# Grouped-query cross attention on eight cores: ScalarE places part of the stacked keys, the second queries are copied sooner, and the first row maxima are turned into the row-score bank

## The chip, the cores and the metric

The kernel runs on the 8 cores of one Trainium2 chip, four on each die. Each core takes 512 query rows of one of four batch elements, with all 1024 context rows of it; no core waits for another. The metric is the device time of the slowest core in microseconds, as the median over runs.

## The reference

A cross attention with grouped keys, a residual and a layer norm, all in float32: 32 query heads, 8 key and value groups, head width 32, so each key group serves four heads. The mask is data; in these inputs it is zero everywhere.

```python
q = hidden_state @ Wq + bq                       # (4, 1024, 1024)
k = encoder_hidden_state @ Wk + bk               # (4, 1024, 256)
v = encoder_hidden_state @ Wv + bv
q = q.reshape(b, l, KVH, GROUPS, HD).transpose(0, 2, 3, 1, 4)
k = k.reshape(b, s, KVH, HD).transpose(0, 2, 1, 3)
scores = jnp.einsum('bkgld,bksd->bkgls', q, k) * scale + mask
attn = jax.nn.softmax(scores, axis=-1)
out = jnp.einsum('bkgls,bksd->bkgld', attn, v)
x = out.transpose(...).reshape(b, l, H) @ Wo + bo + hidden_state
return (x - mean(x)) * rsqrt(var(x) + EPS) * gamma + beta
```

## The kernel before

Every matmul operand is split into a high part (the value rounded for the fast float32 matmul) and a low part (what is left), and a product is three matmuls: high by high, high by low, low by high. Nothing is scheduled by a planner: each engine has its program written out by hand, and semaphores join them. A tile has a place in on-chip memory given in KB, and several tiles share a place one after the other.

**Stages.** First the key projection (L389, L393) with the first query projection in its middle (`q_terms(0, ...)`, L374), then the second query projection, then the values. The value stage makes eight tiles `t`, each of 24 matmuls (L436) in three parts of eight; after a part PE scores a query row block against the keys: a *row score* (`score_q`, L411, two matmuls into `sc_q[r % 2]`). VectorE takes the maximum of each row score (`maximum`, L818), 16 of them for a key group `x`: 4 row tiles by 4 heads. The value stage holds rows 0 to 15 of group 0 and rows 0 and 1 of group 1; with two parts of the third query projection (`q_terms(2, ...)`) come rows 2 to 6 of group 1. Then the rounds begin: for each key group the scores are made again with keys on the partitions (`score_k`, L464), this time less the maximum, exponentiated (L669), multiplied by the values (L475), while the row scores of the next group, the next query projection and GpSimd's sums (L742) go on beside them. At the end comes the output projection (L555) and the norm.

**What a score reads.** `q_stack[m % 3]` holds the queries of group `m` four heads wide: partitions 0 to 31 the high part, 32 to 63 the high part, 64 to 95 the low part, and two rows for the negative maximum. `k_stack` holds the keys of group `g` in the same way as high, low, high. Both are filled by SyncE's copies (`stack_q`: 12 of 64 KB; `stack_k`: three of 128 KB for each group), since the parts have to change partitions. SyncE issues all its copies from one queue in the order of its program, and waits there where the program waits.

**Shared places.** `wq_hi[1]` and `wq_lo[1]`, into which the third query weights are split, lie over `k_out_hi`, so ScalarE's `split_wq(2)` waits until everything has left `k_out_hi`. `junk[1]`, into which VectorE writes while it takes a maximum from row 13 on, lies over `k_out_lo`. `misc`, the right half of `out_misc`, takes the third query projection, and also the maxima of group 0, turned by PE (`turn_max`, L419), which ScalarE (`read_max`, L651) and VectorE (`low_max`, L825) read. So PE waits before `q_terms(2, 0)`:

```python
                if part == 0:
                    pe.wait_ge(wq_lo_done, m + 1)
                    if m == 2:
                        pe.wait_ge(max_ready, 1)
```

The maxima of the later groups are turned into `sc_q[1]`, and row 1 of the group scored then waits for them. `L448` is a small product that tells whether the mask is zero; it needs the mask sums, which ScalarE makes in eight pieces (`sum_mask`, L637).

Of the kernel before, what the change touches and what calls it, by code (L numbers as in the profile page):

```python
# [108 lines left out]
def cross_attention(nc, xT, x_rows, ctxT, mask, maskT, wq, wk, wv, bq, bk, bv, wo, bo, gamma, beta, identity, out):  # L109
# [3 lines left out]
    with ExitStack() as st:  # L113
# [93 lines left out]
        k_loaded = sems("k_loaded", 4)  # L207
# [19 lines left out]
        K_SETS = ((0, 1), (1, 4), (4, 6), (6, 8))  # L227
        K_SET_OF = [i for i, (a, b) in enumerate(K_SETS) for _ in range(a, b)]

# [32 lines left out]
        def _(sp):  # L262
# [60 lines left out]
            stack_k(0)  # L323
            load_wq(2)
            stack_k(1)
            load_mask(3)
            sp.wait_ge(wv_lo_done, 1)
            sp.wait_ge(k_out2, 4)
            stack_k(2)
            stack_k(3)  # L330
            stack_q(1)
            load_wq(3)
# [25 lines left out]
        def _(pe):  # L358
            def q_terms(m, part):
# [55 lines left out]
            def turn_max(x):  # L415
# [3 lines left out]
                nc.tensor.transpose(max_bank(x)[0:MAX_WIDE, 0:P], row_max[:, start:start + MAX_WIDE], ident[:]).then_inc(max_turned, 1)  # L419
# [9 lines left out]
            for t in range(ST):  # L429
# [5 lines left out]
                for n, (k, a, w) in enumerate(terms):  # L435
# [3 lines left out]
                    if n % CT == CT - 1:  # L439
                        score_rows("v", t, n // CT)  # L440
                    if t == ST - 1 and n == 2 * CT - 1:
                        pe.wait_ge(v_added, 6)
# [3 lines left out]
                        pe.wait_ge(ones_set, 1)  # L446
                        pe.wait_ge(mask_summed, NC * TT)
                        nc.tensor.matmul(out_ps[0:D, 0:TT * NC], ones[:], mask_abs[:], start=True, stop=True).then_inc(mask_met, 1)  # L448
# [137 lines left out]
        def _(act):  # L586
            def split_wq(m):
# [53 lines left out]
            q_out(1)  # L641
            sum_mask(1)
# [4 lines left out]
            def read_max(x):  # L647
# [3 lines left out]
                nc.scalar.activation(neg_max_t[max_rows(x), 0], max_bank(x)[max_rows(x), 0:P], ACT.Copy, scale=-1.0).then_inc(max_high, 1)  # L651
# [110 lines left out]
        def _(dve):  # L762
# [40 lines left out]
            def maximum(x, r):  # L803
# [8 lines left out]
                if (x, r) == (0, EARLY_ROWS + 1):  # L812
                    for i in range(2):
                        dve.wait_ge(k_loaded[i], 48 * (K_SETS[i][1] - K_SETS[i][0]))
# [7 lines left out]
            def low_max(x):  # L822

                dve.wait_ge(max_high, x + 1)
                nc.vector.scalar_tensor_tensor(neg_max_t[max_rows(x), 1], max_bank(x)[max_rows(x), 0:P], -1.0,  # L825
# [73 lines left out]

            low_max(0)  # L900
            dve.wait_ge(mask_met, 1)
            nc.vector.tensor_reduce(mask_sum[:], out_ps[0:D, 0:TT * NC], AX.X, ALU.add).then_inc(flag_step, 1)
            dve.wait_ge(flag_step, 1)
            nc.vector.tensor_scalar(flag[:], mask_sum[:], 0.0, None, ALU.not_equal).then_inc(flag_step, 2)
# [139 lines left out]
```

## Time and profile before

| | |
|---|---|
| median of 3 runs | 387.27 us (386.67 to 389.91) |
| the profiled execution's own time | 388.15 us |
| its span, slowest core (core 6) | 386.4 us |
| spans of the 8 cores | 380.3 to 386.4 us |
| PE, VectorE, ScalarE, GpSimd busy on core 6 | 93%, 77%, 51%, 58% of the span |

A span runs from a core's first instruction to its last; the execution's time is 1.75 us longer than the slowest span. Busy shares are averages over stages with different limits. In the profile SPq is the queue in which SyncE issues copies, PEld is PE's weight load, and a row's bracket tells how long the engine stood idle before the row and who ended it.

### The profile page before, as it was taken

Reading aid. Unit: us, or ns where it says so; the run is one execution under the profiler, and the core shown is the slowest. Engines: PE = TensorE matmul, PEld = TensorE weight load, DVE = VectorE, ACT = ScalarE, POOL = GpSimd, SP = SyncE. Lnnn points to the kernel's source line nnn. Section 1 sums busy time; section 2 is a strip of 40 time slices with the busy share of each in tenths; the row PEclk is TensorE's granted clock in tenths of the full one; section 3 lists DMA queues with packets and bytes.
Section 4 is the critical chain, followed back from the end, with each engine's and each line's share of the span. In section 5 each row is a group of like instructions: output and inputs, shape, how many; then the busy total and the mean of one; then the engine's idle time right before and its main releaser. Section 6 shows DMA issues by size and latency. Waiting matters only on the chain.

```text
span 386.4 us, 5135 instructions; the slowest of 8 cores (380.3 to 386.4 us)
## 1 busy us (share of the span) xinstructions
PE 360.9 (93%) x1826; PEld 221.5 (57%) x1826; DVE 297.0 (77%) x432; ACT 196.4 (51%) x356; POOL 224.2 (58%) x93
## 2 busy tenths in 40 slices
PE   2999999878989999999999999999899999999992
PEld 2868999655546546544654653654444343478881
DVE  2685589754867996998899799797797547994974
ACT  4666421103665665666666556556575796521000
POOL 0000700000599799799799979979968949960000
PEclk9999999869999999999999999999899999999997
DMA  6999698400130040032013003002495230000121
GB/s 191 281 296 313 191 233 199 117 3 2 35 104 0 4 134 2 3 75 64 1 37 102 0 6 79 2 2 68 113 293 209 71 150 0 2 0 2 55 109 54
DMA packets 16173, 34.78 MB, mean 90 GB/s; under 512 B 3472, under 2 KB 5008, under 8 KB 15888
## 3 DMA queue, kind: packets, MB, share of 16 engines
q1 hardware_dynamic: 16144, 34.42, 30.5%
q8 instruction: 14, 0.23, 0.3%
q14 instruction: 15, 0.12, 0.1%
HBM read 22.75 MB, written 2.10 MB: 64 GB/s over the span
## 4 chain that ended last, share of the span: by engine, by line
PE 58%; SPq 15%; DVE 15%; issue 6%; DMA 4%; ACT 1%; DVEq 0%
PE sc_k L464 12%; PE sc_q L411 12%; PE out_misc L475 11%; PE out_misc L374 8%; SPq L303 8%; DVE junk L818 5%; SPq L293 4%; PE sc_q L555 3%; DMA x_raw<-xT 3%; PE out_misc L555 3%; PE sc_k L555 3%; PE sc_q L389 2%; DMA q_stack<-q_out_lo 2%; DVE wo_hi L868 1%; PE out_misc L488 1%
## 5 line engine op out<-in xcount | busy, mean ns | idle before, releaser
L742 POOL TENSOR_TENSOR probs<-probs 128x1024 f32<-128x1024 f32 x84 | 204.8, 2458 | 79.5 <-PE out_misc L475 63.1
L818 DVE CUSTOM_DVE_ANT_0 junk<-sc_q,mask_q 128x1024 bf16<-128x1024 f32 x122 | 145.3, 1219 | 40.8 <-PE sc_q L411 38.0
L669 ACT ACTIVATE probs<-sc_k 128x512 f32<-128x512 f32 x236 | 128.4, 597 | 85.9 <-PE sc_k L464 85.5
L411 PE MATMUL sc_q<-k_stack,q_stack 96*128 96x512 f32 x256 | 79.7, 413 | 6.7 <-DMA q_stack<-q_out_lo 2.9
L464 PE MATMUL sc_k<-q_stack,k_stack 98*128 98x512 f32 x236 | 84.7, 435 | 1.0 <-ACT probs L669 1.0
L464 PEld LDWEIGHTS sc_k<-q_stack,k_stack 98*128 98x128 f32 x236 | 40.1, 190 | 61.7 <-ACT probs L669 54.9
L475 PE MATMUL out_misc<-probs,v_sb 128*32 128x512 f32 x512 | 68.8, 609 | 0.1
L411 PEld LDWEIGHTS sc_q<-k_stack,q_stack 96*128 96x128 f32 x256 | 47.3, 196 | 22.9 <-DVE row_max L818 7.3
L735 POOL MEMSET k_stack<- 2x8192 f32 x1 | 6.9, 6933 | 40.4 <-DVE wv_lo L796 40.4
L859 DVE TENSOR_TENSOR probs<-probs 128x1024 f32<-128x1024 f32 x14 | 25.0, 1822 | 5.0 <-PE out_misc L475 5.0
L475 PEld LDWEIGHTS out_misc<-probs,v_sb 128*32 128x32 f32 x512 | 10.1, 108 | 20.2 <-issue 19.7
L374 PE MATMUL out_misc<-x_hi,wq_hi 128*128 128x512 f32 x48 | 19.5, 405 | 1.8 <-DVE neg_max_t L825 1.8
L389 PE MATMUL sc_q<-ctx_hi,wk_hi 128*128 128x512 f32 x32 | 13.5, 421 | 7.3 <-ACT ctx_hi L620 7.3
L374 PE MATMUL out_misc<-x_lo,wq_hi 128*128 128x512 f32 x48 | 19.4, 405 | 0.0
L374 PE MATMUL out_misc<-x_hi,wq_lo 128*128 128x512 f32 x48 | 19.4, 404 | 0.0
L768 DVE TENSOR_TENSOR wq_lo<-wq_raw,wq_hi 128x1024 fp32r<-128x1024 f32 x8 | 16.6, 2072 | 2.1 <-ACT wq_hi L596 2.0
L596 ACT ACTIVATE wq_hi<-wq_raw 128x1024 fp32r<-128x1024 f32 x8 | 8.5, 1060 | 17.6 <-DMA k_stack<-k_out_hi 15.6
L729 ACT ACTIVATE std<-mv,eps 128x1 f32<-128x1 f32 x4 | 1.2, 296 | 31.2 <-DVE mv L968 31.2
L790 DVE TENSOR_TENSOR ctx_lo<-ctx_raw,ctx_hi 128x512 fp32r<-128x512 f32 x16 | 10.8, 691 | 6.5 <-ACT ctx_hi L620 6.5
L555 PE MATMUL sc_q<-over_probs,k_stack 128*128 128x512 f32 x60 | 14.1, 392 | 0.3 <-DVE over_probs L875 0.3
L620 ACT ACTIVATE ctx_hi<-ctx_raw 128x512 fp32r<-128x512 f32 x16 | 10.1, 632 | 7.3 <-DMA ctx_raw<-ctxT 6.9
L389 PE MATMUL sc_q<-ctx_hi,wk_lo 128*128 128x512 f32 x32 | 13.2, 412 | 0.0
(113 smaller groups left out, 469.8 us busy)
## 6 DMA issues: line engine op xcount, KB each, us to landing
ctx_raw<-ctxT SPq DMA_DIRECT2D x16, 256.0 KB, 9.0
wq_raw<-wq SPq DMA_DIRECT2D x8, 512.0 KB, 3.7
q_stack<-q_out_hi SPq DMA_DIRECT2D x64, 64.0 KB, 2.0
wo_raw<-wo SPq DMA_DIRECT2D x8, 512.0 KB, 9.5
x_raw<-xT SPq DMA_DIRECT2D x4, 512.0 KB, 10.0
mask_q<-mask SPq DMA_DIRECT2D x4, 512.0 KB, 12.1
q_stack<-q_out_lo SPq DMA_DIRECT2D x32, 64.0 KB, 2.0
k_stack<-k_out_hi SPq DMA_DIRECT2D x16, 128.0 KB, 3.4
```

Of the source, the lines that this page charges most:

```text
L303: sp.dma_start(f32(q_stack[m % 3][row * D:(row + 1) * D, h]), f32(part[h * D:(h + 1) * D])).then_inc(q_loaded[m % 3], 16)
L374: last = nc.tensor.matmul(q_bank(m), (wq_hi, wq_lo)[w][wq_slot(m)][:, k], a[:, k], start=n == 0, stop=n == len(terms) - 1)
L389: nc.tensor.matmul(bank[2 * m + f], w[:, k, m * P:(m + 1) * P], ctx_hi[:, k, keys], start=k == 0 and n == 0, stop=False)
L411: last = nc.tensor.matmul(sc_q[r % 2][:, f * CH:(f + 1) * CH], q_stack[x % 3][0:R3, h, t * P:(t + 1) * P], k_stack[0:R3, x, f * CH:(f + 1) ...
L464: nc.tensor.matmul(k_bank(x, s, h), k_stack[0:R, x, s * P:(s + 1) * P], q_stack[x % 3][0:R, h], start=True, stop=True).then_inc(k_scored, 1)
L475: last = nc.tensor.matmul(out_ps[h * D:(h + 1) * D], v_sb[:, s, x * D:(x + 1) * D], probs[:, s, h], start=s == 0, stop=s == ST - 1, tile_p ...
L555: last = nc.tensor.matmul(tiles[t][:, cols], o_split[:, g, a, rows], (wo_first, wo_second)[w][g][:, cols], start=g == 0 and i == 0, stop=g ...
L669: nc.scalar.activation(probs[:, s, h], k_bank(x, s, h), ACT.Exp).then_inc(exp_done, 1)
L742: nc.gpsimd.tensor_tensor(flat(to)[:, cols], flat(tile)[:, cols], flat(to)[:, cols], ALU.add).then_inc(key_added, 1)
L768: nc.vector.tensor_tensor(wq_lo[wq_slot(m)][:], wq_raw[:], f32(wq_hi[wq_slot(m)][:]), ALU.subtract).then_inc(wq_lo_done, 1)
L818: nc.vector.tensor_tensor_reduce(out=(early_junk if early and r % 2 else junk[r % 2])[:], in0=sc_q[r % 2][:], in1=mask_q[:, t], scale=1.0, ...
L859: nc.vector.tensor_tensor(flat(ST - 1)[:, cols], flat(ST - 2)[:, cols], flat(ST - 1)[:, cols], ALU.add).then_inc(pair_added, 1)
```

## The change

It does four things.

1. **Keys.** The copies of the high parts of groups 4 to 7 (eight of 128 KB) are gone from SyncE. ScalarE writes them instead, with eight ACTIVATEs of 32x1024 after `q_out(1)` and ahead of `sum_mask(1)`. The low parts of groups 1 and 5, 2 and 6, 3 and 7 go in one copy of 256 KB each. SyncE issues 13 copies for the keys where it issued 24.
2. **Order of SyncE.** Keys of groups 0 and 1, `load_mask(3)`, then the second queries (`stack_q(1)`), then the high parts of groups 2 and 3 and the low parts that are left.
3. **Maxima of group 0.** They are turned into `sc_q[1]`. PE's third query projection no longer waits for `max_ready`; row 1 of group 1 does. `low_max(0)` comes before the last `v_sb` and row 1's maximum on VectorE.
4. **Mask product.** L448 comes eight value matmuls earlier on PE, and VectorE reduces it right behind `low_max(0)`.

Every row score stays where it was among PE's matmuls.

```diff
-            def stack_k(i):
-
-                first, end = K_SETS[i]
-                for g in range(first, end):
-                    at = g * D % P
-                    for row, part in enumerate((k_out_hi, k_out_lo, k_out_hi)):
-                        sp.dma_start(f32(k_stack[row * D:(row + 1) * D, g]), f32(part[at:at + D, g * D // P])).then_inc(k_loaded[i], 16)
+            def stack_k_hi(g):
+
+                at = g * D % P
+                for row in (0, 2):
+                    sp.dma_start(f32(k_stack[row * D:(row + 1) * D, g]), f32(k_out_hi[at:at + D, 0])).then_inc(k_hi_loaded[g], 16)
+
+            def stack_k_lo(i):
+
+                first, halves = K_LO_SETS[i][0], len(K_LO_SETS[i])
+                at, m = first * D % P, first * D // P
+                to = k_stack[D:2 * D, first:first + 4 * halves - 3:4]
+                sp.dma_start(f32(to), f32(k_out_lo[at:at + D, m:m + halves])).then_inc(k_lo_loaded[i], 16)
...
                     pe.wait_ge(wq_lo_done, m + 1)
-                    if m == 2:
-                        pe.wait_ge(max_ready, 1)
-                    elif m > 2:
+                    if m > 2:
...
-                elif r == 1 and x > 1:
+                elif r == 1 and x > 0:
                     pe.wait_ge(max_ready, x)
...
             q_out(1)
+            act.wait_ge(k_out1, 4)
+            act.wait_ge(wv_lo_done, 1)
+            for g in range(4, NX):
+                at = g * D % P
+                for row in (0, 2):
+                    nc.scalar.activation(k_stack[row * D:(row + 1) * D, g], f32(k_out_hi[at:at + D, 1]), ACT.Copy).then_inc(k_placed, 1)
             sum_mask(1)
...
             for t in range(ST):
                 rows("v", t, 0)
                 rows("v", t, 1)
+                if t == ST - 1:
+                    low_max(0)
+                    dve.wait_ge(mask_met, 1)
+                    nc.vector.tensor_reduce(mask_sum[:], out_ps[0:D, 0:TT * NC], AX.X, ALU.add).then_inc(flag_step, 1)
                 dve.wait_ge(v_projected, t + 1)
```

SyncE's queue between the first queries' copies and the third weight load's successor, before (`q_stack_61` is the tile of the second queries):

```order
L265 DMA wq_raw<-wq 128x1024 [waits wq_lo_done]
...
L313 DMA mask_q<-mask 128x1024
L293 DMA k_stack<-k_out_hi 32x1024 [waits k_out2,wv_lo_done]
L293 DMA k_stack<-k_out_lo 32x1024
L293 DMA k_stack<-k_out_hi 32x1024 x2
...
L303 DMA q_stack_61<-q_out_hi 32x512 [waits q_out2]
L303 DMA q_stack_61<-q_out_hi 32x512 x7
L303 DMA q_stack_61<-q_out_lo 32x512 x4
L265 DMA wq_raw<-wq 128x1024 [waits wq_lo_done]
```

The same stretch now:

```order
L261 DMA wq_raw<-wq 128x1024 [waits wq_lo_done]
L287 DMA k_stack<-k_out_hi 32x1024 [waits k_out2,wv_lo_done]
L287 DMA k_stack<-k_out_hi 32x1024
L294 DMA k_stack<-k_out_lo 32x2x1024
L314 DMA mask_q<-mask 128x1024
L304 DMA q_stack_61<-q_out_hi 32x512 [waits q_out2]
L304 DMA q_stack_61<-q_out_hi 32x512 x7
L304 DMA q_stack_61<-q_out_lo 32x512 x4
L287 DMA k_stack<-k_out_hi 32x1024 x4
L294 DMA k_stack<-k_out_lo 32x2x1024 x2
L294 DMA k_stack<-k_out_lo 32x1024
```

The second queries moved from behind all key copies to behind those of groups 0 and 1.

PE at the end of the value stage, before (`q_stack_61` again for rows of group 1):

```order
L411 MATMUL sc_q<-k_stack,q_stack_61 128x512 [waits q_maxed,k_loaded1,q_loaded1]
...
L419 MATMUL out_misc<-ident,row_max 80x128 [waits consts_in,q_maxed,consts_set,v_added]
L448 MATMUL out_misc<-mask_abs,ones 32x8 [waits mask_summed,ones_set]
...
L411 MATMUL sc_q<-k_stack,q_stack_61 128x512 [waits q_maxed]
...
L374 MATMUL out_misc<-x_hi,wq_hi_83 128x512 [waits max_ready,wq_lo_done]
```

And now:

```order
L452 MATMUL out_misc<-mask_abs,ones 32x8 [waits mask_summed,ones_set,v_added]
...
L418 MATMUL sc_q<-k_stack,q_stack_61 128x512 [waits k_hi_loaded1,q_maxed,k_lo_loaded1,q_loaded1]
...
L426 MATMUL sc_q<-ident,row_max 80x128 [waits q_maxed,consts_in,consts_set]
...
L418 MATMUL sc_q<-k_stack,q_stack_61 128x512 [waits q_maxed,max_ready]
...
L377 MATMUL out_misc<-x_hi,wq_hi_83 128x512 [waits wq_lo_done]
```

The wait for `max_ready` moved from the query projection to the row score ahead of it, and the mask product moved ahead of row 0 of group 1.

VectorE at the same place, before:

```order
L818 ISA junk_77,row_max<-sc_q,mask_q 128x1024 [waits q_scored]
L818 ISA row_max 128x1
L825 SCALAR_TENSOR_TENSOR neg_max_t<-out_misc,neg_max_t 16x128 [waits max_high]
L902 TENSOR_REDUCE mask_sum<-out_misc 32x1 [waits mask_met]
L904 TENSOR_SCALAR flag<-mask_sum 32x1 [waits flag_step]
```

And now:

```order
L840 SCALAR_TENSOR_TENSOR neg_max_t<-sc_q,neg_max_t 16x128 [waits max_high]
L912 TENSOR_REDUCE mask_sum<-out_misc 32x1 [waits mask_met]
L914 TENSOR_TENSOR v_sb<-sc_k,bv_r 128x256 [waits v_projected]
L833 ISA junk_77,row_max<-sc_q,mask_q 128x1024 [waits q_scored]
L833 ISA row_max 128x1
L919 TENSOR_SCALAR flag<-mask_sum 32x1 [waits flag_step]
```

`low_max(0)` and the mask's reduction moved ahead of the last value tile and of row 1's maximum.

## Rows read from the trace of the kernel before

**Rows 1.** The page, part 4: shares of the chain that ended last.

```profile
PE 58%; SPq 15%; DVE 15%; issue 6%; DMA 4%; ACT 1%; DVEq 0%
```

**Rows 2.** Cores: span and mean granted clock.

```profile
core 2: 380.3 us, clock 0.997
...
core 6: 386.4 us, clock 0.977
```

**Rows 3.** Windows of core 6: us, busy PE, PEld, DVE, ACT, POOL, PEclk, DMA share, GB/s.

```profile
40.00:60.00 20.00, 20.00 (x143) 18.78 (x142) 13.51 (x23) 5.58 (x15) 6.93 (x1) 1.00 0.82 204
...
84.00:88.00 4.00, 3.38 (x8) 2.48 (x8) 3.22 (x6) 0.00 (x0) 0.00 (x0) 0.50 0.01 2
```

**Rows 4.** Timeline of core 6, PE: start, us, engine, line, what.

```profile
49.79 0.63 PE L411 MATMUL sc_q<-k_stack,q_stack 96*128 96x512 f32 x2
...
71.54 0.63 PE L411 MATMUL sc_q<-k_stack,q_stack 96*128 96x512 f32 x2
74.88 1.05 PE L411 MATMUL sc_q<-k_stack,q_stack 96*128 96x512 f32 x2 [1.76 <-DMA q_stack<-q_out_lo]
...
80.71 0.47 PE L374 MATMUL out_misc<-x_hi,wq_hi 128*128 128x512 f32 x1 [1.76 <-DVE neg_max_t L825]
...
89.55 0.63 PE L464 MATMUL sc_k<-q_stack,k_stack 98*128 98x512 f32 x2
```

**Rows 5.** Timeline of core 6, SyncE's queue of copies.

```profile
45.92 0.55 SPq L293 DMA_DIRECT2D k_stack<-k_out_hi  x1
...
64.03 0.59 SPq L293 DMA_DIRECT2D k_stack<-k_out_hi  x1
64.67 6.22 SPq L303 DMA_DIRECT2D q_stack<-q_out_hi  x8
70.92 2.49 SPq L303 DMA_DIRECT2D q_stack<-q_out_lo  x4
```

**Rows 6.** Timeline of core 2, PE, from row 15 on.

```profile
72.25 0.63 PE L411 MATMUL sc_q<-k_stack,q_stack 96*128 96x512 f32 x2
...
74.58 0.28 PE L419 MATMUL out_misc<-ident,row_max 128*80 128x128 f32 x1 [0.28 <-DVE row_max L818]
...
78.38 0.47 PE L374 MATMUL out_misc<-x_hi,wq_hi 128*128 128x512 f32 x1 [1.76 <-DVE neg_max_t L825]
...
81.95 0.73 PE L411 MATMUL sc_q<-k_stack,q_stack 96*128 96x512 f32 x2 [1.01 <-DVE row_max L818]
...
84.86 0.63 PE L464 MATMUL sc_k<-q_stack,k_stack 98*128 98x512 f32 x2
```

**Rows 7.** Timeline of core 2, VectorE.

```profile
68.30 1.22 DVE L768 TENSOR_TENSOR wq_lo<-wq_raw,wq_hi 128x1024 fp32r<-128x1024 f32 x1 [1.11 <-ACT wq_hi L596]
...
74.48 1.23 DVE L818 CUSTOM_DVE_ANT_0 junk<-sc_q,mask_q 128x1024 bf16<-128x1024 f32 x1
...
76.81 1.23 DVE L818 CUSTOM_DVE_ANT_0 junk<-sc_q,mask_q 128x1024 bf16<-128x1024 f32 x1 [0.20 <-PE sc_q L411]
...
77.96 0.27 DVE L825 SCALAR_TENSOR_TENSOR neg_max_t<-out_misc,neg_max_t 16x128 fp32r<-16x128 f32 x1
```

**Rows 8.** Copies of core 6, 44 to 76 us: count, size, median us to landing.

```profile
k_stack<-k_out_hi SPq DMA_DIRECT2D x16, 128.0 KB, 3.4
```

**Rows 9.** Timeline of core 6, ScalarE.

```profile
36.44 1.92 ACT L624 ACTIVATE wv_hi<-wv_raw 128x2048 fp32r<-128x2048 f32 x1 [1.38 <-DMA wv_raw<-wv]
...
47.30 0.69 ACT L604 ACTIVATE q_out_hi<-sc_k,bq_c 128x512 fp32r<-128x512 f32 x1 [4.96 <-DMA q_stack<-q_out_lo]
...
50.20 0.63 ACT L637 ACTIVATE mask_junk<-mask_q 128x512 bf16<-128x512 f32 x1
...
66.48 1.06 ACT L596 ACTIVATE wq_hi<-wq_raw 128x1024 fp32r<-128x1024 f32 x1 [15.56 <-DMA k_stack<-k_out_hi]
...
76.18 0.27 ACT L651 ACTIVATE neg_max_t<-out_misc 16x128 fp32r<-16x128 f32 x1 [7.27 <-PE out_misc L419]
```

**Rows 10.** Timeline of core 6, VectorE.

```profile
67.58 1.23 DVE L768 TENSOR_TENSOR wq_lo<-wq_raw,wq_hi 128x1024 fp32r<-128x1024 f32 x1
```

More of the change, by code:

```diff
@@ L226, in cross_attention @@
         ALL_ROWS = NX * ROWS
-        K_SETS = ((0, 1), (1, 4), (4, 6), (6, 8))
-        K_SET_OF = [i for i, (a, b) in enumerate(K_SETS) for _ in range(a, b)]
+        K_LO_SETS = ((0,), (1, 5), (2, 6), (3, 7), (4,))
+        K_LO_SET_OF = {g: i for i, groups in enumerate(K_LO_SETS) for g in groups}
         sum_parts = lambda x: (ST - 1,) if ADDS[x] > CHAINS[x] else (ST - 1, *range(CHAINS[x] + 1, ST - 2), CHAINS[x])
@@ L322, in _ @@
             sp.wait_ge(k_out2, 2)
-            stack_k(0)
+            stack_k_hi(0)
+            stack_k_lo(0)
             load_wq(2)
-            stack_k(1)
-            load_mask(3)
             sp.wait_ge(wv_lo_done, 1)
             sp.wait_ge(k_out2, 4)
-            stack_k(2)
-            stack_k(3)
+            stack_k_hi(1)
+            stack_k_lo(1)
+            load_mask(3)
             stack_q(1)
+            for i in range(2, 4):
+                stack_k_hi(i)
+            for i in range(2, 5):
+                stack_k_lo(i)
             load_wq(3)
@@ L418, in turn_max @@
                 start = x % 2 * ROWS
-                nc.tensor.transpose(max_bank(x)[0:MAX_WIDE, 0:P], row_max[:, start:start + MAX_WIDE], ident[:]).then_inc(max_turned, 1)
+                nc.tensor.transpose(sc_q[1][0:MAX_WIDE, 0:P], row_max[:, start:start + MAX_WIDE], ident[:]).then_inc(max_turned, 1)
             def score_rows(*place):
@@ L440, in _ @@
                         score_rows("v", t, n // CT)
+                    if t == ST - 1 and n == CT - 1:
+                        pe.wait_ge(v_added, 6)
+                        pe.wait_ge(ones_set, 1)
+                        pe.wait_ge(mask_summed, NC * TT)
+                        nc.tensor.matmul(out_ps[0:D, 0:TT * NC], ones[:], mask_abs[:], start=True, stop=True).then_inc(mask_met, 1)
                     if t == ST - 1 and n == 2 * CT - 1:
-                        pe.wait_ge(v_added, 6)
                         pe.wait_ge(consts_set, 2)
@@ L591, in split_wq @@
                 elif m == 2:
-                    for i, (first, end) in enumerate(K_SETS):
-                        act.wait_ge(k_loaded[i], 48 * (end - first))
+                    for loaded in k_hi_loaded:
+                        act.wait_ge(loaded, 32)
+                    act.wait_ge(k_placed, 8)
                 else:
@@ L650, in read_max @@
                     act.wait_ge(nm_loaded[(x - 2) % 3], ring(x - 2, 3, 32))
-                nc.scalar.activation(neg_max_t[max_rows(x), 0], max_bank(x)[max_rows(x), 0:P], ACT.Copy, scale=-1.0).then_inc(max_high, 1)
+                nc.scalar.activation(neg_max_t[max_rows(x), 0], sc_q[1][max_rows(x), 0:P], ACT.Copy, scale=-1.0).then_inc(max_high, 1)
             def load_mask(n):
@@ L812, in maximum @@
                 if (x, r) == (0, EARLY_ROWS + 1):
-                    for i in range(2):
-                        dve.wait_ge(k_loaded[i], 48 * (K_SETS[i][1] - K_SETS[i][0]))
+                    for i in range(4):
+                        dve.wait_ge(k_lo_loaded[i], 16)
                 if x >= 2 and r == 0:
@@ L824, in low_max @@
                 dve.wait_ge(max_high, x + 1)
-                nc.vector.scalar_tensor_tensor(neg_max_t[max_rows(x), 1], max_bank(x)[max_rows(x), 0:P], -1.0,
+                nc.vector.scalar_tensor_tensor(neg_max_t[max_rows(x), 1], sc_q[1][max_rows(x), 0:P], -1.0,
                                                f32(neg_max_t[max_rows(x), 0]), ALU.mult, ALU.subtract).then_inc(max_ready, 1)
```

18 lines of the change are left out of this document (7 added, 11 removed).

## The prediction, made before the result was known

> **What bounds the kernel now.** I read the chain of work first. PE holds 58% of it, which is no surprise for an engine that is busy nearly all the time, but SPq, the queue in which SyncE issues its copies, holds 15% [rows 1]. A queue that moves no data itself should not stand there, so I looked for the place where PE hangs on it. Next the cores: the time is that of the slowest, core 6 with 386.4 us, while core 2 needs 380.3 us, and the granted clock is 0.977 on the one and 0.997 on the other [rows 2]. The windows of core 6 show where the two part. From 40 to 60 us PE is busy all 20.00 us at clock 1.00, the upper level of 2.4 GHz; from 84 to 88 the clock is 0.50, the lower one of 1.2 GHz, and PE is busy 3.38 of 4 us at work that is stretched by it [rows 3].
>
> What the engines do there is in the timelines. I number the row scores: row 0 of key group 0 is PE's first L411 (49.79 us on core 6), row 15 its sixteenth (71.54), and the stage ends with the first L464 (89.55), where the rounds begin [rows 4]. In between PE stops twice. Row 0 of group 1 reads the second queries, and PE waited 1.76 us for their copy until 74.88. Then the third query projection (L374) waited 1.76 us for `low_max(0)` until 80.71, because the maxima were turned into the bank in which it accumulates. The copy is late because of its place in the queue: SP's 24 key copies, a weight load and a mask load take it from 45.92 to 64.62, and only then come the 12 query copies, the last issued at 73.41 [rows 5].
>
> Core 2 shows the same stage without the first stop and with matmuls of full speed: row 15 at 72.25, L374 at 78.38 after the same 1.76 us, L464 at 84.86 [rows 6]. Here row 15 is late for another reason: VectorE stood 1.11 us before `wq_lo` for ScalarE's `wq_hi` [rows 7], which waits until all key copies have left `k_out_hi`.
>
> From the first L464 on, the cores are alike: 386.4 - 89.55 = 296.85 us on core 6 and 380.3 - 84.86 = 295.4 us on core 2; the other six have 295.4 to 296.9 as well. A core that starts its rounds later ends later by the same amount, so what is won ahead of them should be kept.
>
> **The queue.** After the change the first key copies are as many as before (three), so row 0 stays at 49.79. Eight issues, not 26, then stand before the second queries. At (64.62 - 45.92) / 26 = 0.72 us each they begin at 51.7, take 8.7 us as now (6.22 and 2.49), and end at 60.4. With 2 us to landing, or 3.4 as the key copies have in the crowded stretch [rows 8], they are there by 64; PE asks at 73.2, one row spacing (21.75 / 15 = 1.45 us) and the mask product of 0.2 us after row 15. The 1.76 us are gone with 9 us to spare. Four copies of high parts follow, issued by 63.3. `wq_hi` needs them: 65.2 with the 1.86 us that lay between the last issue and `wq_hi` before (64.62 to 66.48 [rows 5, 9]), 66.7 with 3.4. VectorE started `wq_lo` at 67.58 without having waited [rows 10], so `wq_hi` should start by 66.4: a cost of 0 to 0.3 us here. I take 0, since a third of the key copies' bytes is gone. The low parts of groups 2 and 3 come after, issued by 65 and landed by 68.4; the row maximum that overwrites their source starts at 69.9 on VectorE (67.58 + 1.23 + 1.15). The fourth weight load now stands behind all that in the same place and is issued when `wq_lo` is done, at 68.9, where today it follows the query copies at 73.4. `load_mask(3)` moves up to 51.
>
> **The placements.** Eight ACTIVATEs of 32x1024 go in front of ScalarE's mask sums. The trace has none of that shape. The bounds are 16x128 with 0.27 us and 128x2048 with 1.92 us; I take 128x1024, 1.06 us, for its equal row length [rows 9]. They start at 48.0, when the second queries' high part is read out, and end at 56.5; four mask pieces, which took 3.0 us (47.99 to 50.9), end at 59.5. ScalarE then waits for the copies until 65 as before. Its idle 15.6 us hide the placements, and would hide 1.9 us for each ((66.4 - 48.0 - 3.0) / 8). Behind them queue the mask sums, of which PE now wants the last at 72 and gets it at 68, `wq_hi`, and `read_max(0)`, asked for at 74. The Trainium skill (ScalarE: Activation LUTs, What ACT_TABLE_LOAD costs) puts an ACTIVATE with immediates at 186 ns and 0.833 ns for each element of a row, whatever the number of rows, so an estimate by it is 8 x 1.04 us: the sum stays, the low bound falls away, and rival 4 below would have no chance.
>
> **The maxima.** Turned into `sc_q[1]`, they no longer hold up the projection; row 1 of group 1, which writes that bank, has to wait for them instead. From core 2 [rows 6, 7]: the transposition comes 2.33 us after row 15 (74.58 - 72.25), set by VectorE's maximum of row 15, and the small mask product now ahead of it (0.2 us) lies in that wait. VectorE starts row 0 of group 1 at 74.48 and needs 1.15 us (76.81 to 77.96 for the next row), so 75.63. `low_max(0)` is next now, no longer behind `v_sb` and row 1. From its start to PE's go were 0.42 us (77.96 to 78.38), so PE has row 1's go at 76.05, some 0.4 us after it could have asked, and L374 follows 0.5 us later: row 15 + 4.35 us, where core 2 took 6.13 and core 6 took 9.17. The rest, L374 to L464, is unchanged work: 6.48 us on core 2 (1.01 us of it the wait before row 4), 8.84 us on core 6 at the lower clock.
>
> **The sum** for core 6: 71.54 + 4.35 + 6.48 = 82.4 for the first L464, where 89.55 was. Of these 7.15 us 1.76 are the copy, 1.78 the maxima (6.13 - 4.35) and 3.6 the clock. The span is 386.4 - 7.15 = 379.25, and with the 1.75 us between this execution's time and its span 381.0 us. Core 2 gains 1.1 us before `wq_lo` and 1.8 at the maxima, 380.3 - 2.9 = 377.4; the other six come out between the two, so the slowest core has 379.3. The profiled execution lies 0.9 above the median of 387.27. I do not take that off: the clock loss is what differs between executions, and the forecast has none. **381.0 us**, with 379 to 383 as this case's own range.
>
> **Rivals.**
> 1. *The clock drops all the same* (chance 0.14). Waits of about 0.4, 0.4 and 0.9 us remain in this stage. On core 6 the lower clock cost 2.36 us between L374 and L464 and 1.28 before (9.17 - 6.13 - 1.76): one core in eight with this is 379.3 + 3.6 + 1.75 = 384.6 us. For it: of core 6's two stops of 1.76 us the change leaves part of one, and I cannot tell which brought the clock down. Against: core 2 had 1.76 and 1.01 us of waiting there and its matmuls kept full speed. The Trainium skill (TensorE: Matmul & The Clock Gate, What's actually happening) says that the gate follows how busy PE has lately been and that its looking window runs freely, so that it differs from run to run. By that rule fewer stops make a drop rarer but no single one impossible.
> 2. *The high parts land late* (0.08). On core 2 the landing of the key copies held `wq_hi` 1.11 us too long [rows 7]. The 12 query copies now stand ahead of the last high parts; if that wait stays, and comes to the slowest core too, the time is 382.1 us. This is also the case in which the new order only trades one waiting copy for another.
> 3. *The gain is not kept* (0.08). Half of the 7.15 us comes back as waiting in the first rounds: 384.6 us. Against: the rests of 295.4 and 296.85 us show no such give.
> 4. *Slower* (0.04): a copy between partition groups on ScalarE is much dearer than any row shows. Up to 1.9 us each is hidden; each further tenth moves `wq_hi`, `wq_lo` and row 14 by 0.8 us, since VectorE's queue stands behind `wq_lo`. At 2.8 us each the whole gain is gone; at 3.1 the time is 391 us.
> 5. The forecast: 0.66.
>
> **How the numbers follow.** One per cent, 3.9 us, is about what a measurement of this kernel can tell from no change: faster means under 383.4, slower over 391.1. The forecast and rival 2 are faster, 0.74; rivals 1 and 3 lie within one per cent but for a fringe of 0.03; rival 4 is on the border. That makes 0.77 faster, 0.19 the same, 0.04 slower. For the range I take in rival 2 and most of 1 and 3: 379.0 to 384.8 us.
>
> **What would show it.** PE's row 0 of group 1 has no wait on `q_stack`; the query copies are issued from 51 to 61 us; the placements last about 1.06 us and end by 57; `wq_lo` follows row 11's maximum with no idle time; L374 has no wait on `neg_max_t`, and row 1 of group 1 has one of about 0.4 us; the first L464 comes at 82 to 83 us on every core, with clock 1.00 from 76 to 86. The forecast is wrong if the clock is 0.50 there on any core, if ScalarE reaches `wq_hi` after 66.5, or if the rest after the first L464 is over 297 us.

## The result and the profile after

The changed kernel takes 382.1 us (median of 4 runs, 381.6 to 382.8) where the kernel before took 387.4: 0.987 of it, with a 95% interval of 0.983 to 0.991. Forecast were 381.0 us and a range of 379.0 to 384.8. In the medians and ratios here and below, executions in which some cores ran the whole program at a lower clock are left out, and so are cores 2 and 3 of the first trace of the maxima part alone, which did so.

The profiled execution took 382.0 us. Its cores stand closer together than before [rows 2]:

```profile
core 0: 379.6 us, clock 0.990
core 1: 378.1 us, clock 0.994
core 2: 380.2 us, clock 0.988
...
core 6: 379.3 us, clock 0.989
```

The chain that ended last, on core 2, has SPq at 6% where it had 15% [rows 1]:

```profile
PE 70%; DVE 13%; SPq 6%; issue 5%; DMA 4%; ACT 1%; DVEq 0%
```

PE on core 6 (timeline: start, us, engine, line, what), to be laid beside [rows 4]; L418 is the old L411, L377 the old L374, L472 the old L464. Row 15 is at 71.47 as before. Row 0 of group 1 now follows at 73.24 without a wait, L377 at 76.11 without one, and the first step row comes 7.09 us sooner:

```profile
71.47 0.63 PE L418 MATMUL sc_q<-k_stack,q_stack 96*128 96x512 f32 x2
73.24 0.63 PE L418 MATMUL sc_q<-k_stack,q_stack 96*128 96x512 f32 x2
75.54 0.73 PE L418 MATMUL sc_q<-k_stack,q_stack 96*128 96x512 f32 x2 [0.52 <-DVE neg_max_t L840]
76.11 0.39 PE L377 MATMUL out_misc<-x_hi,wq_hi 128*128 128x512 f32 x1
...
79.58 0.73 PE L418 MATMUL sc_q<-k_stack,q_stack 96*128 96x512 f32 x2 [1.01 <-DVE row_max L833]
...
82.46 0.63 PE L472 MATMUL sc_k<-q_stack,k_stack 98*128 98x512 f32 x2
```

The window of [rows 3] in which the clock stood at 0.50 has 1.00 now:

```profile
84.00:88.00 4.00, 3.55 (x16) 2.01 (x18) 1.92 (x4) 1.94 (x5) 0.00 (x0) 1.00 0.01 4
```

SyncE's queue on core 6 issues the query copies at 50.83 instead of 64.67 [rows 5]:

```profile
50.83 6.77 SPq L304 DMA_DIRECT2D q_stack<-q_out_hi  x8
57.66 2.48 SPq L304 DMA_DIRECT2D q_stack<-q_out_lo  x4
60.18 2.80 SPq L287 DMA_DIRECT2D k_stack<-k_out_hi  x4
63.03 1.94 SPq L294 DMA_DIRECT2D k_stack<-k_out_lo  x3
68.78 0.33 SPq L261 DMA_DIRECT2D wq_raw<-wq  x1
```

The placements fill what was idle on ScalarE: eight in 8.62 us, 1.08 each, and `wq_hi` starts at 64.88 where it started at 66.48 [rows 9]. It still waits 4.29 us for the copies:

```profile
48.90 8.62 ACT L656 ACTIVATE k_stack<-k_out_hi 32x1024 fp32r<-32x1024 f32 x8
...
64.88 1.06 ACT L605 ACTIVATE wq_hi<-wq_raw 128x1024 fp32r<-128x1024 f32 x1 [4.29 <-DMA k_stack<-k_out_hi]
```

For all that follows one measure is useful: **the stage**, from PE's first row score to its first step row. On core 6 it was 89.55 - 49.79 = 39.8 us. Over the eight cores it was 35.0 to 39.8 us before and is 32.6 to 32.7 after. What follows, from the first step row to the end of the span, is **the rest**: 295.4 to 296.8 us before, 295.5 to 296.8 after. The wait for the second queries ahead of row 0 of group 1 is called the copy stop, and what shortens it (the placements, the merged low parts and the new order) the copies' part.

### The profile page after: what moved, and what is told of

It is laid out like the page before. It is cut to its first block, busy times and chain, and to the rows that moved or that the text cites. A ratio compares the mean times of both kernels' runs of the same rounds, so it can differ in the third digit from the quotient of the medians.

```text
span 380.2 us, 5142 instructions; the slowest of 8 cores (378.1 to 380.2 us)
## 1 busy us (share of the span) xinstructions
PE 357.5 (94%) x1826; PEld 219.0 (58%) x1826; DVE 296.4 (78%) x432; ACT 204.8 (54%) x364; POOL 224.2 (59%) x93
## 4 chain that ended last, share of the span: by engine, by line
PE 70%; DVE 13%; SPq 6%; issue 5%; DMA 4%; ACT 1%; DVEq 0%
PE sc_q L418 14%; PE sc_k L472 13%; PE out_misc L483 12%; PE out_misc L377 9%; DVE junk L833 4%; SPq L304 4%; PE out_misc L443 3%; PE sc_k L377 3%; PE sc_q L563 3%; PE out_misc L563 3%; PE sc_k L563 3%; PE sc_k L443 3%; DMA x_raw<-xT 3%; PE sc_q L392 2%; DVE wo_hi L883 1%
## 5 line engine op out<-in xcount | busy, mean ns | idle before, releaser
L833 DVE CUSTOM_DVE_ANT_0 junk<-sc_q,mask_q 128x1024 bf16<-128x1024 f32 x122 | 145.4, 1219 | 35.5 <-PE sc_q L418 32.6
L472 PE MATMUL sc_k<-q_stack,k_stack 98*128 98x512 f32 x236 | 84.7, 435 | 1.0 <-ACT probs L684 1.0
L418 PE MATMUL sc_q<-k_stack,q_stack 96*128 96x512 f32 x256 | 77.3, 403 | 6.0 <-DVE row_max L833 2.8
L472 PEld LDWEIGHTS sc_k<-q_stack,k_stack 98*128 98x128 f32 x236 | 40.1, 190 | 62.4 <-ACT probs L684 53.7
L418 PEld LDWEIGHTS sc_q<-k_stack,q_stack 96*128 96x128 f32 x256 | 45.4, 189 | 21.1 <-DVE row_max L833 6.6
L377 PE MATMUL out_misc<-x_hi,wq_hi 128*128 128x512 f32 x48 | 18.9, 394 | 0.0
L377 PE MATMUL out_misc<-x_hi,wq_lo 128*128 128x512 f32 x48 | 18.9, 394 | 0.0
L377 PE MATMUL out_misc<-x_lo,wq_hi 128*128 128x512 f32 x48 | 18.8, 391 | 0.0
L563 PEld LDWEIGHTS sc_q<-over_probs,k_stack 128*128 128x128 f32 x60 | 11.2, 188 | 3.1 <-DVE over_probs L890 0.8
```

Of the source, the lines that this page charges most:

```text
L377: last = nc.tensor.matmul(q_bank(m), (wq_hi, wq_lo)[w][wq_slot(m)][:, k], a[:, k], start=n == 0, stop=n == len(terms) - 1)
L418: last = nc.tensor.matmul(sc_q[r % 2][:, f * CH:(f + 1) * CH], q_stack[x % 3][0:R3, h, t * P:(t + 1) * P], k_stack[0:R3, x, f * CH:(f + 1) ...
L472: nc.tensor.matmul(k_bank(x, s, h), k_stack[0:R, x, s * P:(s + 1) * P], q_stack[x % 3][0:R, h], start=True, stop=True).then_inc(k_scored, 1)
L563: last = nc.tensor.matmul(tiles[t][:, cols], o_split[:, g, a, rows], (wo_first, wo_second)[w][g][:, cols], start=g == 0 and i == 0, stop=g ...
L833: nc.vector.tensor_tensor_reduce(out=(early_junk if early and r % 2 else junk[r % 2])[:], in0=sc_q[r % 2][:], in1=mask_q[:, t], scale=1.0, ...
```

## The experiments

Each set ran on a chip of its own, beside runs of the kernel before (medians 385.8, 385.3 and 386.9 us). So kernels of one set are compared by their times, and those of different sets by their ratios to before. The changed kernel itself stands in set 3 only.

| set | kernel | us | ratio to before | 95% |
|---|---|---|---|---|
| 1 | maxima part undone | 385.2 | 0.997 | 0.994 to 1.000 |
| 1 | maxima part alone | 382.1 | 0.989 | 0.985 to 0.993 |
| 1 | no placements | 388.1 | 1.004 | 1.000 to 1.009 |
| 1 | placed twice | 383.6 | 0.991 | 0.987 to 0.996 |
| 2 | second queries last | 381.8 | 0.991 | 0.988 to 0.994 |
| 2 | Q2_ROWS (2, 3) | 380.7 | 0.988 | 0.985 to 0.991 |
| 2 | third row late | 380.4 | 0.987 | 0.984 to 0.990 |
| 2 | both row moves | 380.4 | 0.986 | 0.983 to 0.989 |
| 3 | stop filled | 383.9 | 0.992 | 0.989 to 0.995 |
| 3 | the changed kernel | 382.5 | 0.988 | 0.983 to 0.993 |
| 3 | three moves | 381.0 | 0.984 | 0.979 to 0.988 |
| 3 | maxima part alone, again | 384.0 | 0.993 | 0.990 to 0.995 |

**The maxima part undone.** The edit of the changed kernel; the mask product, `low_max(0)` and the mask's reduction go back too:

```diff
+        def max_bank(x):
+            return misc if x == 0 else sc_q[1]
...
+                    if m == 2:
+                        pe.wait_ge(max_ready, 1)
...
-                elif r == 1 and x > 0:
+                elif r == 1 and x > 1:
```

> The kernel after with the maxima part alone undone: the first maxima are turned into the misc bank again, after the second product for the first queries, PE waits for their result ahead of q_terms(2), and the mask product stands where it stood; placements and the order of the copies stay. My theory (each stop has its own price, the clock is lost only with both): the copy stop stays gone (row 0 of group 1 starts right behind row 15), the 1.76 us ahead of q_terms(2) are back, the granted clock holds at 1.00 between 76 and 92, the time is 382.1 + 1.8 = 383.9 us, 383.4 to 384.5. Rival A (one stop of 1.76 us is enough to lose the clock): the slices behind 82 fall to about 0.5 and 3 to 3.6 us more go, 387 to 387.5. Rival B (the maxima part was worth nothing, all was the copies'): 382.1.

The copy stop is gone on all eight cores and the 1.76 us at the projection are back. My theory of the clock fell: with this stop alone the clock drops on six of eight cores. Core 4 is one of the two that kept it, core 6 the worst of those that did not. PE's stop on core 4:

```profile
77.06 0.47 PE L383 MATMUL out_misc<-x_hi,wq_hi 128*128 128x512 f32 x1 [1.76 <-DVE neg_max_t L845]
```

the same stop and the first step row on core 6:

```profile
77.95 0.47 PE L383 MATMUL out_misc<-x_hi,wq_hi 128*128 128x512 f32 x1 [1.76 <-DVE neg_max_t L845]
...
86.78 0.63 PE L477 MATMUL sc_k<-q_stack,k_stack 98*128 98x512 f32 x2
```

and the windows of core 6, with 0.89, 0.50 and 0.76 for the clock:

```profile
76.00:80.00 4.00, 2.24 (x8) 1.72 (x8) 1.82 (x6) 0.00 (x0) 0.00 (x0) 0.89 0.02 6
80.00:84.00 4.00, 3.38 (x8) 2.17 (x7) 2.79 (x5) 0.00 (x0) 0.00 (x0) 0.50 0.01 2
84.00:88.00 4.00, 3.45 (x12) 2.41 (x10) 2.14 (x5) 0.73 (x2) 0.00 (x0) 0.76 0.00 0
```

The stage is 34.2 us on the two cores at full clock and 35.6 to 36.6 us on the six others. The same stop drops the clock or not, from core to core. The copies' part alone moves the time by only 0.6 us, 0.1 to 0.6%.

**The maxima part alone.** The kernel before, with the diff of the maxima, the mask product and VectorE's order only:

```diff
-                    if m == 2:
-                        pe.wait_ge(max_ready, 1)
-                    elif m > 2:
+                    if m > 2:
...
-                elif r == 1 and x > 1:
+                elif r == 1 and x > 0:
```

> The kernel before with the maxima part alone: maxima into the row-score bank, no wait of PE ahead of q_terms(2), the mask product four products later; all key parts are copied by SyncE in the old order, no placements. My theory: the copy stop of 1.76 us ahead of row 0 of group 1 stays, the later one goes, the clock holds at 1.00, and the time is 387.4 - 1.8 - 3.6 = 382.0 plus the 1.8 us of the copy stop, 383.9 us, 383.4 to 384.6. Rival A (one stop alone loses the clock): 387.4 - 1.8 = 385.6 if the slow stretch is kept whole. Rival B (the maxima part moves nothing, its stop is replaced by another wait at row 1): 387.4. Both this run and the one with the maxima part undone at 383.9 would show that the two parts do not add up: 3.5 us each on the other's absence, 5.3 together.

> The kernel before with the maxima part alone, once more, on the same chip as the changed kernel. It tells what the placements and the copies' new order are worth once no stop of 1.76 us is left: by the earlier profile 0 to 1.1 us from first scores to first step row, by core, as ScalarE's wq_hi is late on those whose copies start late. If that is so, the slowest core's time is 0.3 to 1.1 us above the changed kernel's; if the copies' part is worth what I had priced alone (1.76 us), 1.8 us above; if nothing, equal.

The first run gave 382.1 us, 3.7 less than before; the second, beside the changed kernel, 384.0, which is 2.9 less than before and 1.5 more than the changed kernel. By ratio the part alone is worth 0.8 to 1.1%. In the first run's trace the clock is 1.00 from 72 to 92 us on the six cores read. The copy stop of 1.76 us that I expected is not there: 0.68 us on core 0, 0.23 on core 7, none elsewhere. On cores 4 and 6 the same late queue shows in another place, as 1.16 and 0.50 us before row 14, which waits for VectorE behind `wq_lo`. On core 3 of the second run that costs most. PE stops 2.19 us and the clock drops behind it, so that this core needs 383.7 us while the others need 378.2 to 380.6. PE's row 14 there:

```profile
72.84 0.74 PE L409 MATMUL sc_q<-k_stack,q_stack 96*128 96x512 f32 x2 [2.19 <-DVE row_max L817]
```

and the windows of the same core, with 0.80 and 0.77 for the clock:

```profile
72.00:76.00 4.00, 3.16 (x16) 2.39 (x17) 3.83 (x8) 0.00 (x0) 0.00 (x0) 0.80 0.67 165
76.00:80.00 4.00, 3.39 (x20) 2.98 (x19) 2.38 (x7) 1.22 (x2) 0.00 (x0) 0.77 0.00 0
```

So this is what the copies' part removes once the maxima are out of the way: no fixed stop, but lateness of 0 to 2.2 us, which shows as a stop on 10 of the 14 cores read in these two traces.

**The stop filled.** The kernel with the maxima part undone; PE works through the stop instead of standing still, on products that nothing uses:

```diff
+            for again in range(7):
+                nc.tensor.matmul(out_ps, ctx_hi[:, 0, 0:P], ctx_hi[:, 0, 0:CH], start=True, stop=True)
+            pe.wait_ge(ones_set, 1)
+            pe.wait_ge(mask_summed, NC * TT)
+            nc.tensor.matmul(out_ps[0:D, 0:TT * NC], ones[:], mask_abs[:], start=True, stop=True).then_inc(mask_met, 1)
             for part in range(len(Q2_ROWS)):
                 q_terms(2, part)
```

> The kernel with the maxima part undone (first edit), in which PE fills the 1.76 us ahead of q_terms(2) with seven 128x512 products of the contexts with themselves into out_ps (7 x 0.24 = 1.7 us; their result is overwritten by the mask product, which is moved behind them). Nothing else waits less than in that kernel. My theory (the clock falls because TensorE stood still, not because the chain is long): q_terms(2) starts as late as there, the clock is 1.00 between 76 and 84 on every core instead of on 2 of 8, first scores to first step row take 34.2 us on every core, where it was 34.2 on cores 0 and 4 and 35.6 to 36.6 on the others: 385.2 - 1.4 to 2.4 = 382.8 to 383.8. Rival (the slice that falls is laid to something else, such as the maxima's chain or the copies): slices of 0.5 to 0.8 stay and the time is 385.2.

Core 0, PE: the seven products run where the stop was, and the projection starts right behind them and the mask product:

```profile
75.28 0.63 PE L424 MATMUL sc_q<-k_stack,q_stack 96*128 96x512 f32 x2
75.75 1.78 PE L460 MATMUL out_misc<-ctx_hi 128*128 128x512 f32 x7
77.46 0.23 PE L463 MATMUL out_misc<-mask_abs,ones 128*32 128x8 f32 x2
77.67 0.47 PE L383 MATMUL out_misc<-x_hi,wq_hi 128*128 128x512 f32 x1
```

Its window of 80 to 84 us, in which core 6 above had 0.50:

```profile
80.00:84.00 4.00, 2.99 (x13) 2.24 (x13) 3.47 (x6) 0.00 (x0) 0.00 (x0) 1.00 0.01 2
```

The clock is 1.00 from 68 to 92 us on all eight cores, and the stage is 33.8 to 34.0 us on every core. The ratio is 0.992 against 0.997 with the stop empty. The chain and the copies are those of the kernel with the stop empty, so this shows the cause of the fall: TensorE standing still. How much hung on it is less sure. Of the stage 0.35 us is not the clock's: the mask product now runs inside the stop instead of ahead of row 1, and PE comes from row 15 to the next row score in 1.99 us instead of 2.34 on core 0. And the two ratios come from two chips, with intervals that overlap. So the half a per cent between them is a rough figure, and not all of it is the clock's.

**No placements.** SyncE copies the high parts of groups 4 to 7 as well, in the new order:

```diff
-            for i in range(2, 4):
+            for i in range(2, 8):
                 stack_k_hi(i)
...
-            for g in range(4, NX):
-                at = g * D % P
-                for row in (0, 2):
-                    nc.scalar.activation(k_stack[row * D:(row + 1) * D, g], f32(k_out_hi[at:at + D, 1]), ACT.Copy).then_inc(k_placed, 1)
```

> The kernel after, but the high parts of key groups 4 to 7 are copied by SyncE like the others (8 more issues) in the new order, and ScalarE places nothing. My theory (the placements free SyncE's queue): 8 issues x 0.70 us are 5.6 us more in the queue; the key copies land about 70 instead of 64.6, so ScalarE's wq_hi begins at 70.2 to 70.8 instead of 64.9, wq_lo on VectorE about 73.2 instead of 67.5, and PE's first q_terms of the stretch waits: 382.1 + 3.5 to 4.5 = 385.6 to 386.6, and with a stop of that length perhaps slices below 1.00 behind it, up to 389. Rival (the placements are not needed, the order of the copies does it): 382.1.

The eight issues push the high parts to 58.62 + 7.89 = 66.5 us on core 0 (the queue's row below); `wq_hi` starts at 68.58 there, VectorE stands 2.97 us before `wq_lo`, and PE stops before row 14, by 3.09 us on core 1. The stage is 35.2 to 38.2 us. The time is 6.0 us worse than that of the maxima part alone: the new order without the placements is harmful. Against the kernel before it is 2.3 us worse, which is only just clear of nothing (1.000 to 1.009).

```profile
56.10 2.48 SPq L304 DMA_DIRECT2D q_stack<-q_out_lo  x4
58.62 7.89 SPq L287 DMA_DIRECT2D k_stack<-k_out_hi  x12
```

PE's row 14 on core 1:

```profile
73.71 0.50 PE L415 MATMUL sc_q<-k_stack,q_stack 96*128 96x512 f32 x1 [3.09 <-DVE row_max L823]
```

The clock falls behind this stop on the six cores on which it is 2.09 to 3.13 us, and stays on cores 3 and 4 with 2.52 and 2.38.

**Placed twice.** Each placement done again behind the first eight, with all waits moved up by eight:

```diff
-            for g in range(4, NX):
+            for again in range(2):
+                wait(act, k_placed, 8 * again)
+                for g in range(4, NX):
```

> The kernel after with each of the 8 placements done twice by ScalarE, the second set behind a wait for the first: 8.6 us more of ScalarE at 57.6 us. The mask sums behind them end at about 69.2 instead of 60.5, past the 64.9 at which wq_hi can start now. My theory (a slack of 4.3 us on core 6 and 5.6 on core 2, which are the idle times ahead of wq_hi): of 8.7 us 4.4 are hidden by core 6's idle time and 3.1 by core 2's copies that end later, so wq_hi is 4.3 and 3.0 us late. Of that the 1.1 us that TensorE's first projection product is away from wq_lo may be hidden: 384.5 to 386.5, most likely 385. Rival A (ScalarE has nothing on the path here, as what it makes is not needed for 8 us): 382.1. Rival B (the mask sums are not ordered ahead of wq_hi, so all is hidden up to the second placements' own end at 66.2): 382.5 to 383.

The second row below is ScalarE's `wq_hi` on core 0. It now starts at 68.80 with no wait for copies, VectorE stands 1.22 to 1.79 us before `wq_lo`, and PE 1.33 to 1.90 us before row 14; the stage is 33.9 to 34.1 us on seven cores and 36.0 on core 0, where the clock fell as well. So 8.7 us more on ScalarE cost 1.3 us in the stage, and the rest was hidden. I had expected 385; it is 383.6. `wq_hi` starts at 66.7 to 68.8 us on seven cores (69.8 on core 3, which began late), where I had said 69.2.

```profile
48.53 17.28 ACT L658 ACTIVATE k_stack<-k_out_hi 32x1024 fp32r<-32x1024 f32 x16
...
68.80 1.04 ACT L605 ACTIVATE wq_hi<-wq_raw 128x1024 fp32r<-128x1024 f32 x1
```

**Second queries last.** In the changed kernel `stack_q(1)` goes behind the key copies:

```diff
-            stack_q(1)
             for i in range(2, 4):
                 stack_k_hi(i)
             for i in range(2, 5):
                 stack_k_lo(i)
+            stack_q(1)
```

> The kernel after with one move in SyncE's queue: the 12 copies of the second queries go behind the 7 copies of the keys, as before the change; nothing else moves. My theory: the query copies are then issued from 56 to 65.5 on core 6 (57 to 66.7 on core 2) and land about 68; row 0 of group 1 reads them at 73.2 and 74.1, 5 us later, so nothing waits there. The keys' copies end 9.2 us sooner, wq_hi starts at the end of the mask sums (60.5) instead of 64.9, and that is not on the path either: 382.1, 381.6 to 382.6. So of the change's two halves for the copy stop (fewer issues, sooner copies) the issues alone do it. Rival (queries must go first): a wait of 0.5 us or more ahead of row 0 of group 1, 382.6 to 383.9.

Nothing waits: the stage is 32.6 us on every core, the query copies are issued from 56.7 to 65.4 us on core 1, and the time is 381.8. By ratio that is 0.991, against 0.987 and 0.988 for the changed kernel, with intervals that overlap. The 11 issues fewer make the queue short enough; that the queries go first adds nothing that shows. Eight of the 11 are the placements' and three come from the merged low parts, and no run takes these two apart in the old order.

**Three edits of rows.** `Q2_ROWS = (2, 3)`; the third row of step 5 of the sixth key group one step later; and both.

```diff
-ROWS_AT = [(1, 3, 2, 2, 1, 2, 2, 3)] * 5 + [(1, 3, 2, 2, 1, 3, 2, 2), (1, 2, 2, 2, 2, 0, 0, 0), (0,) * 8]
+ROWS_AT = [(1, 3, 2, 2, 1, 2, 2, 3)] * 5 + [(1, 3, 2, 2, 1, 2, 3, 2), (1, 2, 2, 2, 2, 0, 0, 0), (0,) * 8]
...
-Q2_ROWS = (3, 2)
+Q2_ROWS = (2, 3)
```

> The kernel after with Q2_ROWS = (2, 3) for (3, 2): rows 1 and 2 of group 1, then q_terms' second part, then three rows. My theory: the 1.01 us stop ahead of row 4 of group 1, which waits for a score bank that VectorE still reads, is spread over VectorE's own work: if VectorE has idle time before those rows it shrinks, if VectorE is the bound there it only moves. VectorE's two maxima take 2 x 1.1 us and PE's two rows of products less, so I expect a part: 381.1 to 382.1, most likely 381.9. Rival A (the stop goes whole): 381.1. Rival B (it moves and grows): 382.5 to 383.

> The kernel after with the three rows of step 5 of the sixth key group (the ones about 265 us) one step later: 1, 3, 2, 2, 1, 2, 3, 2 for 1, 3, 2, 2, 1, 3, 2, 2. In the kernel after, PE stops 0.15 and then 1.00 us there for a score bank (the third row in a row), and six of eight cores show slices of 0.5 to 0.9 granted clock behind it, with tails 1.3 us longer than the two cores that have none. My theory (that stop brings the dip): no stop of 1.0 us, no slice under 1.00 between 255 and 285, and 382.1 - 1.3 to - 2.3 = 379.8 to 380.8. Rival A (the stop goes, the dip stays): 381.1. Rival B (the third row waits at step 6 just so, with its dip): 382.1.

> The two changes of rows in one kernel: Q2_ROWS = (2, 3), and the third row of the sixth key group one step later. My theory: they lie 180 us apart and add up: 382.1 - 0.2 - 1.3 to 2.3 = 379.6 to 380.8. Rival: whatever each alone gives is given back at the end (the last context piece is bound by something else), 382.1.

In the changed kernel core 2 stops twice near 267 us, and the clock falls behind that (PE's rows, then the windows):

```profile
267.10 0.73 PE L418 MATMUL sc_q<-k_stack,q_stack 96*128 96x512 f32 x2 [0.15 <-DVE neg_max_t L840]
268.83 1.04 PE L418 MATMUL sc_q<-k_stack,q_stack 96*128 96x512 f32 x2 [1.00 <-DVE row_max L833]
```

```profile
265.00:270.00 5.00, 3.85 (x18) 1.98 (x11) 4.93 (x11) 2.41 (x5) 4.86 (x3) 0.91 0.05 13
270.00:275.00 5.00, 5.00 (x22) 1.79 (x24) 2.75 (x5) 2.65 (x5) 4.86 (x3) 0.75 0.85 219
```

It falls so on 6 of 8 cores, and those have 296.6 to 296.8 us behind the first step row, where the two others have 295.5 and 295.7. With the row a step later, core 4:

```profile
266.56 0.73 PE L418 MATMUL sc_q<-k_stack,q_stack 96*128 96x512 f32 x2 [0.15 <-DVE neg_max_t L840]
270.03 0.73 PE L418 MATMUL sc_q<-k_stack,q_stack 96*128 96x512 f32 x2 [0.16 <-DVE row_max L833]
271.35 0.73 PE L418 MATMUL sc_q<-k_stack,q_stack 96*128 96x512 f32 x2 [0.58 <-DVE row_max L833]
```

```profile
270.00:275.00 5.00, 4.38 (x21) 2.37 (x21) 3.64 (x7) 2.36 (x5) 4.73 (x3) 1.00 0.95 258
```

The stop of 1.00 us has become 0.16 and 0.58, the clock holds on all eight cores, and the rest is 295.4 to 296.0 us, as on the two cores of the changed kernel that kept the clock. So what the traces show gained is the clock's alone, and the shorter waiting as such gave nothing. The other profiles bear this out. In ten of them, those of the kernel before and of the changed kernel included, PE has the stop of 1.00 us, and the clock fell behind it on 33 of 80 cores. In the three in which the row is a step later it fell there on none of 24.

In time the gain is less plain, as the changed kernel itself is not in this set. By ratio the third row late is no better than it (0.987 and 0.987). The nearest kernel in the set is second queries last, with 381.8 us against 380.4.

`Q2_ROWS` turns the 1.01 us of the stage into 0.31 and 0.43; the stage stays at 32.6 and the rest becomes 294.7 to 294.9 on cores that keep the clock, 0.7 us less. The two do not add up in full: both together need 380.4 us as the third row alone does, though the median span over all cores falls from 377.8 to 377.4.

**The changed kernel again, and three moves.** The changed kernel, unedited, for set 3; and with the two edits of rows and the queries last.

> The changed kernel itself, unedited, so that it stands on the same chip as the others of this set: about 0.987 of before, 382 us. From first scores to first step row 32.6 us on every core, clock 1.00 there, and slices of 0.7 to 0.9 around 265 to 275 on four to six cores.

> The changed kernel with the three moves tried so far together: the second queries' copies behind the keys' copies, Q2_ROWS = (2, 3), and the third row of the sixth key group one step later. My theory: the first is worth nothing and the other two 1.3 to 2 us: 0.982 to 0.986 of before, 380.0 to 380.6 us where the changed kernel has 382.1. Rival (the copies' order gives one of these back, as the query copies and the copies of wq then come together): 382.

The changed kernel has 382.5 us, the three moves 381.0: 1.5 less. The ratio is the lowest of all (0.984), in overlap with that of the changed kernel, but on this chip all five executions of the three moves (380.4 to 381.3 us) lie below all five of the changed kernel (381.3 to 383.5). In the changed kernel's second profile the clock falls near 270 us on two cores, where I had said four to six. With the three moves it falls nowhere near 270 us; core 0, the slowest, has one window of 0.66 from 105 to 110 us instead.

## Why the prediction was right, and where it was off

The time was 382.1 us for a forecast of 381.0, and the mechanism forecast for core 6 came as written: 7.09 us off the first step row for 7.15. By the prediction's own border of one per cent, 383.4 us, the kernel is faster, though the interval of the ratio, up to 0.991, reaches just over it.

- *The queue.* Query copies from 51 to 61 us: 50.8 to 60.1. `wq_hi` at 65.2 to 66.4: 64.88, a little sooner. The fourth weight load at 68.9: 68.78. No wait on `q_stack` on any core.
- *The placements.* 1.06 us each, ended by 57: 1.08, ended at 57.5, since they started at 48.90 and not at 48.0. Hidden, as said. Placing twice shows how deep: 8.7 us more cost 1.3 us of the stage. For rival 4 this is a test: at 2.16 us for each (17.28 / 8) its slack of 1.9 us lets 8 x 0.26 = 2.1 us through, and 1.3 came. The Trainium skill's cost of an ACTIVATE by row length (ScalarE: Activation LUTs, What ACT_TABLE_LOAD costs), by which the estimate was 1.04 us, agrees with the 1.08.
- *The maxima.* Row 1 of group 1 waits 0.52 us (0.4 said), L377 none, and the stop is gone.
- *The clock.* 1.00 from 76 to 92 us on all cores: rival 1 did not happen. But the prediction had left open which stop brought the clock down, and had counted against a fall that core 2 kept its clock with 1.76 us. That was no good sign: the single stop loses the clock on six of eight cores of one profile. The trace of the kernel before could have told. Core 1 had no stop ahead of the one at the projection, and its clock fell to 0.81 and then 0.77:

```profile
77.97 0.47 PE L374 MATMUL out_misc<-x_hi,wq_hi 128*128 128x512 f32 x1 [1.76 <-DVE neg_max_t L825]
```

```profile
76.00:80.00 4.00, 2.24 (x7) 1.64 (x7) 1.84 (x6) 1.06 (x1) 0.00 (x0) 0.81 0.03 7
80.00:84.00 4.00, 3.29 (x11) 2.18 (x10) 2.49 (x5) 0.00 (x0) 0.00 (x0) 0.77 0.00 2
```

  The clock held after the change because the stop was gone. The Trainium skill's sentence that the gate's window runs freely (TensorE: Matmul & The Clock Gate, What's actually happening) agrees with a stop of one length that loses the clock on some cores and not on others.
- *The high parts late (rival 2) and the gain not kept (rival 3).* `wq_lo` has no idle time on any core, and the rests are 295.5 to 296.8 us as before, so neither happened.
- *The sum.* Its failed step is the one that carried the slowest core over. I let core 6 stay the slowest, with its first row score at 49.79 us. In the profiled execution the slowest is core 2, which starts last, at 50.64: 50.64 + 32.74 + 296.8 + 1.8 = 382.0 us. Its start is 0.85 us of the 1.0 that are missing in that execution; the remaining 0.15 is in the stage (32.74 for 32.6) and in what lies around the span. A rest of 296.8 was in the sum already, as core 6's, so the dip of the clock near 270 us was in the forecast without being seen. That was luck. Core 2 itself was forecast at 377.4 us and needed 380.2: it started 1.18 us later than before, and with the clock down near 270 us its rest was 1.4 us longer (296.8 for 295.4). Which core starts late and which loses the clock changes from one execution to the next. In the changed kernel's second profile core 4 starts last, at 50.90, and needs 378.9 us, while core 7, with a rest of 296.6, needs 379.5.
- *The shares.* The prediction split 7.15 us into copy 1.76, maxima 1.78 and clock 3.6, as terms that add up on one core. For the kernel's time the terms were mis-sized: the maxima part alone is worth 2.9 to 3.7 us, as it takes its stop and most of the lost clock with it (13 of the 14 cores read keep the clock); the copies' part alone 0.6 us, and 1.5 us on top of the maxima part. The copy stop stood on three cores of the profile before (0.78, 1.72 and 1.76 us); on cores 0, 2, 5 and 7 the late queue showed as a stop of 0.3 to 1.4 us at row 14 instead, and on core 1 not at all.

## What to carry to other kernels

A stop of TensorE costs its length and can cost the clock behind it: with the stop of 1.76 us on five and six of eight cores in two profiles. In a time that the slowest of eight cores sets, it pays to remove the stop that every core has, even if another is as long on the core that is slowest now; and the new time is then set by whichever core has the largest sum of start, stage and rest, so take these from all cores and not from the old slowest. Where a stop cannot be removed, work that nobody needs may keep the clock: here seven such products kept it on all eight cores, and the ratio was 0.992 instead of 0.997.

## What the runs showed of the hardware

- How long a stop is does not decide alone whether the clock (2.4 GHz, the upper level) falls. Stops of 1.76 us lost it on six of eight cores in one profile; of the stops at row 14, 2.09, 2.19 and 1.90 us lost it and 2.38 and 2.52 did not; those of 1.33 to 1.50 kept it on seven of seven cores. Near 267 us a stop of 1.00 us, mostly with one of 0.15 to 0.19 ahead of it, lost it on 1 to 6 of eight cores in ten profiles. In the stage of the changed kernel a stop of 1.01 us, 4 us behind one of 0.5, lost it on none of eight cores. So where a stop stands matters too; what it is about the place stays open.
- What a fall costs: 1.4 to 2.4 us in the stage, 0.9 to 2.0 us near 270 (the rests of the cores that lost the clock there against those of the same profile that kept it, in three profiles).
- A ScalarE copy of 32x1024 elements from one partition group to another took 1.08 us, as much as one of 128x1024 (1.06 us), so it is paid by row length and not by the number of rows.
- On core 6 the high parts' copies, 8 where there were 16, landed in a median of 2.4 us instead of 3.4 [rows 8]; over the eight cores it was 2.3 to 3.3 us instead of 3.1 to 5.2:

```profile
k_stack<-k_out_hi SPq DMA_DIRECT2D x8, 128.0 KB, 2.4
```
